# Reordering ScalarE's and VectorE's turns in the expert tiles of an adaLN block

**Trace summary.** One profiled execution on the slowest core, in us unless ns is written; L12 is line 12 of the kernel. 1 busy time (PEld: TensorE's weight loads), 2 busy tenths in 40 slices (PEclk: granted clock), 3 DMA queues, 4 the chain that ended last, 5 costly groups with the idle time before them and its releaser, 6 DMA issues.

```text
span 1044.7 us, 22343 instructions
## 1 busy us (share of the span) xinstructions
PE 864.0 (83%) x5989; PEld 790.3 (76%) x5990; DVE 653.7 (63%) x1737; ACT 479.3 (46%) x879; POOL 422.9 (40%) x407
## 2 busy tenths in 40 slices
PE   6899997579988988998569988888888889988930
PEld 5687886468877867877459988888888888988830
DVE  5687874568777867876725655565555555555541
ACT  4566452134544444444345455554455555445420
POOL 3625301013244144143303555545555555555542
PEclk9899999579999999999769999989999999999975
DMA  8020000402022022022751233423333332334421
GB/s 285 29 81 1 1 1 19 142 1 73 12 84 84 1 84 83 0 85 83 241 192 50 78 82 82 135 67 79 79 82 80 81 75 64 72 71 82 85 47 33
DMA packets 64378, 78.51 MB, mean 75 GB/s; under 512 B 23089, under 2 KB 52746, under 8 KB 64176
## 3 DMA queue, kind: packets, MB, share of 16 engines
q0 software_dynamic: 21568, 35.20, 13.6%
q1 hardware_dynamic: 41392, 41.12, 12.5%
q10 hardware_dynamic: 1344, 1.31, 0.4%
HBM read 45.44 MB, written 41.55 MB: 83 GB/s over the span
## 4 chain that ended last, share of the span: by engine, by line
issue 13%; DVE 10%; ACT 8%; PE 6%; DVEq 5%; ACTq 5%; DMA 3%; POOL 1%; POOLq 0%; SPq 0%
PE psUp L1668 6%; ACT gu L1739 4%; ACT gTh L1744 4%; DVEq L875 3%; ACTq L875 3%; DVE gTl L1786 2%; DVE top L1826 2%; DVE yc L1807 2%; DMA gx<-shared_part,meta 1%; DVE eT L1781 1%; DMA out<-fin,oidx 1%; POOL out L1912 1%; DVE own L1795 1%; DVE top L1828 1%; ACT ys L1752 0%
## 5 line engine op out<-in xcount | busy, mean ns | idle before, releaser
L1668 PE MATMUL psUp<-eT,wup 128*128 128x256 f32 x1632 | 209.1, 289 | 54.6 <-DVE eT L1781 51.0
L1668 PEld LDWEIGHTS psUp<-eT,wup 128*128 128x128 f32 x1632 | 202.5, 196 | 61.2 <-issue 61.2
L1690 PE MATMUL psE<-wdn,gTh 128*128 128x256 f32 x1088 | 197.1, 284 | 0.0
L1690 PEld LDWEIGHTS psE<-wdn,gTh 128*128 128x128 f32 x1088 | 167.6, 190 | 0.0
L1690 PE MATMUL psE<-wdn,gTl 128*128 128x256 f32 x544 | 152.8, 281 | 0.0
L1786 DVE TENSOR_TENSOR gTl<-gu,gTh 128x512 fp32r<-128x512 f32 x136 | 93.8, 690 | 86.3 <-ACT gTh L1744 86.3
L1739 ACT ACTIVATE gu<-psUp,ubias 128x256 f32<-128x256 f32 x272 | 113.9, 470 | 62.5 <-PE psUp L1668 59.5
L1905 POOL DMA_INDIRECT shared_part<-ys,widx x68 | 71.8, 1056 | 130.2 <-ACT ys L1752 64.2
L1912 POOL DMA_INDIRECT out<-fin,oidx x68 | 109.9, 1616 | 29.0 <-issue 19.2
L1894 POOL DMA_INDIRECT gx<-shared_part,meta x68 | 76.2, 1121 | 94.3 <-DMA shared_part<-ys,widx 66.0
L1036 PE MATMUL psU<-h2T,su 128*128 128x512 f32 x384 | 103.9, 406 | 8.5 <-ACT gf L1118 8.5
(11 more groups left out here) (264 smaller groups left out, 1441.1 us busy)
## 6 DMA issues: line engine op xcount, KB each, us to landing
hin<-expert_in SPq DMA_DIRECT2D x36, 256.0 KB
X<-in_L_attn_x SPq DMA_DIRECT2D x8, 512.0 KB, 7.7
shared_part<-prow SPq DMA_DIRECT2D x8, 512.0 KB, 6.3
out<-X SPq DMA_DIRECT2D x8, 512.0 KB
shared_part<-sh SPq DMA_DIRECT2D x7, 512.0 KB, 3.3
raw_up<-in_L_ffn_up_w SPq DMA_DIRECT2D x3, 1024.0 KB, 5.5
raw_dn<-in_L_ffn_down_w SPq DMA_DIRECT2D x3, 1024.0 KB, 9.7
expert_in<-prow SPq DMA_DIRECT2D x8, 272.0 KB, 7.7
```

The source lines that it names most:

```text
L1668: mm = nc.tensor.matmul(psU[:, c, (m % 2) * TR:(m % 2 + 1) * TR], wup[s][:, a, k, m * P:(m + 1) * P], eT[:, u, b, k], start=(n == 0), stop ...
L1690: mm = nc.tensor.matmul(psE[:, u, h * C:(h + 1) * C], (gTh, gTl)[a][:, u, m, h * P:(h + 1) * P], wdn[s][:, b, m], start=(n == 0), stop=(n ...
```

**Old kernel.**

- time, median of 3 runs: 1046.54 us (1043.61 to 1047.54)
- the profiled execution's own time: 1046.57 us
- its span: 1044.7 us
- granted TensorE clock, mean: 0.939
- TensorE matmul, busy share: 83%
- VectorE, busy share: 63%
- ScalarE, busy share: 46%
- GpSimd, busy share: 40%
- from 600 to 650 us: busy of 50 us: TensorE 43.56, VectorE 29.38, ScalarE 27.24, GpSimd 27.66

**Computes.**

```python
h = layernorm(x) * (1 + ca) + sa
x = x + ga * attention(h)              # linear attention, two key/value sets
h = layernorm(x) * (1 + cb) + sb
scores = sigmoid(h @ gate_w + bias)    # 8 experts, each token goes to its best 2
w = normalised top-2 scores, zero for the other experts
up = einsum('th,ehi->tei', h, up_w) + up_b          # 256 -> 1024
eo = einsum('tei,eih->teh', gelu(up), down_w) + down_b
combined = einsum('teh,te->th', eo * 0.1, w)
shared = (gelu(h @ sw_up + sb_up) @ sw_down + sb_down) * 0.1
out = shared + combined
out = out / (max(abs(out), axis=-1) + 1e-6)
return x + gb * out
```

**Change tried.** It reorders ScalarE's and VectorE's programs in the expert tiles; TensorE's, GpSimd's and the transfers' stay as they are, but for the loop bounds. The biased result, the gate scaling and the sum of tile j-1 open body j instead of closing body j-1. Table loads stand at the head of a body; a tile without new weights no longer loads the entry of `ktab`. `targets` goes ahead of the second `ahead`. The rows' high part (`high`) goes ahead of the last gelu chunk, and the rows' low part (`low`) ahead of the last gelu low part. Four tiles instead of two stand ahead of the loop.

```diff
-        body(0, 0, True, 0)
-        body(1, 1, True, 0)
-        with eng.Fori(1, FULL // 2 - 1) as i:
+        for j in range(4):
+            body(j, j % 2, True, j // 2)
+        with eng.Fori(2, FULL // 2 - 1) as i:
...
 # ScalarE
-            def ahead(j, which):
-                e = entry(act, ntab, j, E - 1)
-                k = entry(act, ktab, j, E)
-                with act.If_ne(act.to_reg(e), 0):
+            def ahead(j, new, which):
+                with act.If_ne(act.to_reg(new), 0):
+                    k = entry(act, ktab, j, E)
                     slot = entry(act, stab, j, 2)
...
             def chunks(j, u, e):
                 for c in range(MC):
...
+                    if c == MC - 1:
+                        high(j + 1, 1 - u)
+                    chunk(j, u, e, c)
...
             def body(j, u, more, i):
-                ahead(j, (0,))
+                new = entry(act, ntab, j, E - 1)
                 if more:
-                    gelu(j + 1, 1 - u)
-                    high(j + 2, u)
-                ahead(j, (1,))
-                part_out(j, u, i)
+                    e1 = entry(act, etab, j + 1, E - 1)
+                if later(j, 1):
+                    part_out(j - 1, 1 - u, i - 1 + u, entry(act, etab, j - 1, E - 1))
+                ahead(j, new, (0,))
+                if more and isinstance(j, int) and j + 1 >= FULL:
...
+                elif more:
+                    chunks(j + 1, 1 - u, e1)
+                ahead(j, new, (1,))
...
 # VectorE
-            def ahead(j, which):
-                e = entry(dve, ntab, j, E - 1)
-                k = entry(dve, ktab, j, E)
-                with dve.If_ne(dve.to_reg(e), 0):
+            def ahead(j, new, which):
+                with dve.If_ne(dve.to_reg(new), 0):
+                    k = entry(dve, ktab, j, E)
                     slot = entry(dve, stab, j, 2)
...
             def end(j, u, more):
...
                     low_g(j + 1, 1 - u, 2)
-                if more:
-                    low_g(j + 1, 1 - u, 3)
+
+            def start(j, u, i):
+                e = entry(dve, etab, j - 1, E - 1)
+                result(j - 1, 1 - u, e)
+                total(j - 1, 1 - u, 32 * i + 32 * u, e)
...
             def body(j, u, more, i):
+                new = entry(dve, ntab, j, E - 1)
                 if later(j, 1):
-                    total(j - 1, 1 - u, 32 * i + 32 * u)
-                ahead(j, (0,))
+                    start(j, u, i)
+                ahead(j, new, (0,))
...
                 else:
                     end(j, u, more)
-                if more:
-                    low(j + 2, u)
-                ahead(j, (1,))
+                    if more:
+                        low(j + 2, u)
+                        low_g(j + 1, 1 - u, MC - 1)
                 targets(j, u, i)
-                result(j, u, i)
+                ahead(j, new, (1,))
```

More of the change, by code:

```diff
@@ L1723, in high, with chunk, part_out @@
                 nc.scalar.copy(eT[:, u, 0].rearrange("p k n -> p (k n)"), psH[:]).then_inc(ht_hi, 1)
[L1725 to L1731, removed]
+            def chunk(j, u, e, c):
+                wait(act, eu_mm, MC * j + c + 1)
+                if later(j, 1) or c >= 2:
+                    wait(act, eu_lo, MC * j + c - 1)
+                for m in range(2):
+                    nc.scalar.activation(gu[:, c % 2, m], psU[:, c, m * TR:(m + 1) * TR], ACT.Gelu,
+                                         bias=ubias[:, bass.ds(e * MK + 2 * c + m, 1)]).then_inc(eu_g, 1)
+                act.wait_ge(eu_g, MK * j + 2 * c + 2)
+                if later(j, 2):
+                    act.wait_ge(ey_mm, j - 1)
+                nc.scalar.copy(gTh[:, u, 2 * c:2 * c + 2], gu[:, c % 2]).then_inc(eu_hi, 1)
             def chunks(j, u, e):
                 for c in range(MC):
[L1735 to L1747, removed]
+                    if c == MC - 1:
+                        high(j + 1, 1 - u)
+                    chunk(j, u, e, c)
+            def part_out(j, u, i, e):
                 wait(act, ey_ev, j + 1)
@@ L1753, in part_out, with last @@
                                          ).then_inc(y_ok, 1)
+            def last(j):
+                part_out(j - 1, 1 - j % 2, (j - 1) // 2, entry(act, etab, j - 1, E - 1))
             def body(j, u, more, i):
-                ahead(j, (0,))
+                new = entry(act, ntab, j, E - 1)
                 if more:
-                    gelu(j + 1, 1 - u)
-                    high(j + 2, u)
-                ahead(j, (1,))
-                part_out(j, u, i)
+                    e1 = entry(act, etab, j + 1, E - 1)
[3 more added lines that the diff above has]
+                if more and isinstance(j, int) and j + 1 >= FULL:
+                    with needed(act, j + 1):
+                        chunks(j + 1, 1 - u, e1)
+                    with unneeded(act, j + 1):
+                        high(j + 2, u)
+                elif more:
+                    chunks(j + 1, 1 - u, e1)
+                ahead(j, new, (1,))
             high(0, 0)
-            gelu(0, 0)
-            high(1, 1)
-            tiles(act, body)
+            chunks(0, 0, entry(act, etab, 0, E - 1))
+            tiles(act, body, last)
         @block.vector
         def _(dve):
-            def ahead(j, which):
-                e = entry(dve, ntab, j, E - 1)
-                k = entry(dve, ktab, j, E)
-                with dve.If_ne(dve.to_reg(e), 0):
+            def ahead(j, new, which):
+                with dve.If_ne(dve.to_reg(new), 0):
+                    k = entry(dve, ktab, j, E)
                     slot = entry(dve, stab, j, 2)
@@ L1800, in targets, with result @@
                 nc.vector.scalar_tensor_tensor(oidx[:, u], sec[:], -float(BIG), tok, ALU.mult, ALU.add).then_inc(ix_ok, 1)
-            def result(j, u, i):
-                e = entry(dve, etab, j, E - 1)
+            def result(j, u, e):
                 wait(dve, ey_mm, j + 1)
@@ L1808, in result, with total @@
                                         dbias[:, bass.ds(e, 1), :].broadcast_to([P, 2, C]), ALU.add).then_inc(ey_ev, 1)
-            def total(j, u, landed):
-                e = entry(dve, etab, j, E - 1)
+            def total(j, u, landed, e):
                 wait(dve, g_in[u], landed)
@@ L1849, in end @@
                     low_g(j + 1, 1 - u, 2)
-                if more:
-                    low_g(j + 1, 1 - u, 3)
+            def start(j, u, i):
+                e = entry(dve, etab, j - 1, E - 1)
+                result(j - 1, 1 - u, e)
+                total(j - 1, 1 - u, 32 * i + 32 * u, e)
             def last(j):
-                u, i = j % 2, j // 2
-                total(j - 1, 1 - u, 32 * i + 32 * u)
-                end(j, u, False)
+                start(j, j % 2, j // 2)
+                end(j, j % 2, False)
             def body(j, u, more, i):
+                new = entry(dve, ntab, j, E - 1)
                 if later(j, 1):
-                    total(j - 1, 1 - u, 32 * i + 32 * u)
-                ahead(j, (0,))
+                    start(j, u, i)
+                ahead(j, new, (0,))
                 if more and isinstance(j, int) and j + 1 >= FULL:
@@ L1865, in body @@
                         end(j, u, True)
+                        low(j + 2, u)
+                        low_g(j + 1, 1 - u, MC - 1)
                     with unneeded(dve, j + 1):
                         end(j, u, False)
+                        low(j + 2, u)
                 else:
                     end(j, u, more)
-                if more:
-                    low(j + 2, u)
-                ahead(j, (1,))
+                    if more:
+                        low(j + 2, u)
+                        low_g(j + 1, 1 - u, MC - 1)
                 targets(j, u, i)
-                result(j, u, i)
+                ahead(j, new, (1,))
             low(0, 0)
             for c in range(MC):
+                if c == MC - 1:
+                    low(1, 1)
                 low_g(0, 0, c)
-            low(1, 1)
             dve.wait_ge(db_in, 16)
```

**Outcome.** The change makes the kernel faster by 5.4%, 56.5 us where 34 us were forecast.

The account below looks back on a forecast made before the run. The prediction took a loop between VectorE and ScalarE as the bound: 0.9 us a tile from ScalarE's loads plus 0.1 to 0.2 from VectorE's, about 1.1 over some 31 tiles, 34 us, gives 1011 us, 8 times in 10 between 994 and 1028.

Parts of the forecast that it names:

- A loop between the two engines: Expert tiles: VectorE and ScalarE wait on each other; TensorE waits 29 times, 49.5 us, for the rows' low part.
- Gelu is late because of table loads on ScalarE: Between gate scaling and gelu: 2.01 us of idle ScalarE, with three table loads in the code there.
- The rival: Gelu truly waits for the up product, nothing of the 2.01 us returns: 1062 us; chance of slower by over 0.5%: 0.04.
- The three loads on ScalarE: Taken out from between gate scaling and gelu, to run while ScalarE would wait for the biased result: 0.9 us a tile.
- VectorE's four loads fewer: Four of six go, about one on the loop (before own and yc), whose branch moves there: 0.1 to 0.2 us saved.
- The order of the rows' high and low parts: Moving high ahead of the last gelu shifts a like amount on both engines: nothing on the loop.
- 34 us together: About 1.1 us a tile over some 31 tiles, under the 49.5 us that TensorE could give back.

**Why the prediction was wrong in size.**

The main cause of the gain is that table loads into registers no longer stand in the serial loop between VectorE and ScalarE. With ScalarE's part of the change alone the kernel took 1017.7 us, with VectorE's alone 1038.3 us, with both 992.3 us, and 989.1 us with the order of the rows' high and low parts as well; before it took 1043.9 to 1045.6 us. In the changed kernel with only ScalarE's loads put back it took 1027.8 us, with only VectorE's six 1010.7 us.

- **A loop between the two engines binds, not TensorE's work, and TensorE waits for the rows' low part.** Right. That wait fell from 49.5 to 3.4 us, and a turn of the loop, the mean time from one biased result to the next, from 13.76 us to 12.01 us, which is about TensorE's own work.
- **Gelu is late because of table loads on ScalarE, not because of the up product.** Right. The rival, by which gelu waits for the up product and the kernel becomes slower, is ruled out: gelu now begins at 709.11 us, over a microsecond ahead of the end of the up product that the profile had named as its releaser.
- **The three loads on ScalarE are worth 0.9 us a tile, 28 us in all.** This came out for the kernel with ScalarE's part alone, 0.94 us a turn (13.76 to 12.82 us) and 26 us in all, but by luck. The idle time between gate scaling and gelu did not shrink by half, it closed from 1.6 to 2.0 us down to nothing; the rest was taken up by VectorE, the next point. Put back into the changed kernel, ScalarE's loads cost 1.5 us a turn (12.01 to 13.48 us), 39 us in all.
- **Of VectorE's four loads fewer only about one lies on the loop, 0.1 to 0.2 us a tile.** This is the step that failed: VectorE's part is worth 0.8 us a turn once ScalarE's loads are gone (12.82 to 12.01 us), and perhaps more, since TensorE's work ends the gain there. The step was read from a trace in which VectorE waited about 2 us for gelu in each turn, so that its loads ahead of gelu's first low part cost nothing. With ScalarE's part alone, gelu's first high part was ready 3.33 us after the biased result began, but VectorE (bias, sum, two loads, branch) came to the low part only 4.01 us after it; gelu's third chunk waits for that low part, because it reuses its buffer. ScalarE then waited 21.5 us for gelu's low parts, where it had waited 0.7 us. Adding VectorE's part gave another 25 us (1017.7 to 992.3 us), 4 to 8 times the 3 to 6 us that the prediction's 0.1 to 0.2 us a tile make over 31 tiles. How this divides between the loads ahead of the biased result and those behind it is not shown: three loads put back behind it left the turn at 12.0 us, where TensorE's work hides them, and all six put back made it 12.5 us.
- **The order of the rows' high and low parts gives nothing on the loop.** Wrong, though it hardly shows in the result. Of two kernels that both have ScalarE's loads between gate scaling and gelu, the one with the old order took 1038.3 us and the one with the new order 1027.8 us (one execution), 13.77 and 13.48 us a turn: with the old order VectorE's last low part waits for ScalarE. In the changed kernel, where TensorE binds, the order gives about 3 us, 992.3 against 989.1, with intervals that touch.
- **34 us together, under what TensorE can give back, so TensorE does not become the bound.** Wrong, by the failed step. TensorE, idle 50.5 us from 560 us to its last up product before, is idle 8.3 us after, and from 690 to 745 us its operations are 98% of the chain that ended last. The sum also took 31 tiles where there are 34, and 34 us off the 1046.5 us of before make 1012.5 us and not the 1011 us forecast; both are small. From the first to the last up product the time fell by 48.3 us; a further 4.9 us came behind it, which the prediction had not counted. Of these, 4.6 us lie ahead of the last biased result, which began 27.2 us after the last up product's start before and 22.6 us after. It is 22.6 us in both kernels that have all the table loads moved and 24.7 to 29.8 us in every other, so that this is most likely the same loop in the last tiles; no run took it apart further.

So the direction and the first half of the mechanism, ScalarE's loads on a loop, were right; the size, 34 us forecast against 56.5 us, fell short mainly by VectorE's half of the loads, and by what came in the last tiles.

**What to carry to other kernels.**

Where a loop passes through two engines, price the loads, branches and waits on every branch of it, and also on the branch that waits today: taking time from one branch alone uncovers the other, here nearly half of the gain. A load of a table entry into a register that stood between two dependent operations was time on the loop; ScalarE's loads, moved to where it waits for the biased result anyway, left no idle time ahead of gelu. What the whole set of such moves can give is bounded by the next engine's own work in the same stretch, so work that floor out from its operations. Here it was reached: 5.92 us of up product, about 0.5 us of transposes and 5.47 us of down product make 11.9 us of the 12.0 us a turn.

**What the runs showed of the hardware that was not expected.**

A table load costs more than its longest row shows. These rows are from ScalarE's three loads between gate scaling and gelu in the kernel before, from the chain of waits (L1713 is the weight branch):

```profile
714.04 0.28 ACTq L875
714.35 0.15 ACTq L875
714.58 0.04 ACTq L875
714.64 0.29 ACTq L875
714.95 0.15 ACTq L875
715.18 0.04 ACTq L1713
...
715.49 0.28 ACTq L875
```
